# Reordered early loads, a split first projection and late weights in a fused gated-recurrence and FFN layer

## The diff under test

Block 2's x is loaded once the second half of wa has landed instead of at the start, and the first weight load is issued when the first tile of x is in instead of the second. The norm of blocks 0 and 1 runs tile by tile (statistics, root, reciprocal, normalise) instead of for both tiles at once, with one square root issued early on ScalarE. k of blocks 0 and 1 is computed as three quarters of block 0, three of block 1, then the last quarter of each, and wv comes in four pieces. The loads of wkT and wrT, which were queued with the others at the start, are issued when block 2's `xhat` transposes have landed, and when block 0's `xh2` transposes have landed; wvT follows. Multiplying `xhat` by gamma for block 2 comes behind the residual of block 0. Block 3 is staged in `xkb` instead of `stg2`, with the waits that go with it.

```diff
-PIECES = {"wk": 4, "wv": 2, ...}
+PIECES = {"wk": 4, "wv": 4, ...}
+K_PAIR = ((0, 0), (0, 1), (0, 2), (1, 0), (1, 1), (1, 2), (0, 3), (1, 3))
...
     def stage1_of(b):
-        return stg2 if b == 3 else stg1
+        return xkb if b == 3 else stg1
...
+    def nth(stage, b, j):
+        if stage == "k" and b < 2:
+            return K_PAIR.index((b, j)) + 1
+        return 4 * b + j + 1
...
         def turn(b):
-            for ti in (1, 0):
+            for ti in range(NTI):
...
-        attn_in("k", 0, None, 0, True)
+        attn_in("k", 0, None, 0, True, (0, 1, 2))
         turn(1)
         eng.wait_ge(pro_xhat, 4)
-        attn_in("k", 1, None, 0)
+        attn_in("k", 1, None, 0, False, (0, 1, 2))
+        attn_in("k", 0, None, 0, True, (3,))
+        attn_in("k", 1, None, 0, False, (3,))
         attn_in("v", 0, k_ev, 0, True)
-        attn_in("v", 1, k_ev, 4)
+        attn_in("v", 1, k_ev, 1)
...
         def pro_norm(b):                                  # VectorE
-            at = 9 * b
             for ti in range(NTI):
+                at = 11 * b + 6 * ti
                 eng.wait_ge(x_in[b][ti], 16)
-                moments(b, ti, pro_stat, at + 3 * ti)
-            eng.wait_ge(pro_stat, at + 6)
-            nc.vector.tensor_scalar(sml[:, 0:2], var, LN1_SCALE, LN1_OFF, OP.mult, OP.add).then_inc(pro_stat, 1)
-            eng.wait_ge(pro_root, b + 1)
+                moments(b, ti, pro_stat, at)
+                eng.wait_ge(pro_stat, at + 3)
+                nc.vector.tensor_scalar(sml[:, ti:ti + 1], mv[:, 2 * ti + 1:2 * ti + 2], LN1_SCALE, LN1_OFF,
+                                        OP.mult, OP.add).then_inc(pro_stat, 1)
+                eng.wait_ge(pro_root, 2 * b + ti + 1)
...
             for ti in range(NTI):                         # normalise2
                 if b > 0:
                     eng.wait_ge(xh2_in[ti], 16 * b)
-                if b == 3:
-                    eng.wait_ge(xhat_in[ti], 32)
...
+            if b == 2:                                    # shift_mix
+                for ti in range(NTI):
+                    eng.wait_ge(xhat_in[ti], 32)
...
+        nc.vector.memset(sml[:, 6:7], 1.0).then_inc(root_ok, 1)
...
         times_gate(1)
-        times_gamma(2)
         eng.wait_ge(pro_norm0, 2)
         eng.wait_ge(pro_norm1, 2)
         residual(0)
+        times_gamma(2)
         normalise2(0)
...
             elif b == 3:                                  # sums, ScalarE
-                for t in range(NTI):
-                    eng.wait_ge(xh2_in[t], 48)
+                eng.wait_ge(mm["kk"], 4)
...
+        eng.wait_ge(root_ok, 1)                           # ScalarE, ahead of pro_norm
+        nc.scalar.activation(sml[:, 7:8], sml[:, 6:7], AF.Sqrt).then_inc(root_ok, 1)
...
-        eng.wait_ge(x_in[0][1], 16)                       # GpSimd
-        for n in ("wk", "wv", "wa", "wq", "wg", "wo", "wkT", "wrT"):
+        eng.wait_ge(x_in[0][0], 16)
+        for n in ("wk", "wv", "wa", "wq", "wg", "wo"):
             load_weight(n)
         ln1(2)
+        for ti in range(NTI):
+            eng.wait_ge(xhat_in[ti], 16)
+        load_weight("wkT")
+        ln2(0)
+        for ti in range(NTI):
+            eng.wait_ge(xh2_in[ti], 16)
+        load_weight("wrT")
         eng.wait_ge(y2_done, 8)
         load_weight("wvT")
-        ln2(0)
         ln2(1)
...
         load_x(0)                                         # SyncE
         load_x(1)
+        eng.wait_ge(w_in["wa"][1], 16)
         load_x(2)
         to_xhat(2)
         to_xh2(0)
```

More of the change, by code:

```diff
@@ L23 @@
 BY_TOKEN = ("wo", "wrT", "wvT")
-PIECES = {"wk": 4, "wv": 2, "wa": 2, "wq": 2, "wg": 2, "wkT": 2, "wo": 2, "wrT": 2, "wvT": 2}
+PIECES = {"wk": 4, "wv": 4, "wa": 2, "wq": 2, "wg": 2, "wkT": 2, "wo": 2, "wrT": 2, "wvT": 2}
+K_PAIR = ((0, 0), (0, 1), (0, 2), (1, 0), (1, 1), (1, 2), (0, 3), (1, 3))
 LN1_SCALE, LN1_OFF = (D + EPS) / D, (EPS * EPS) / D
@@ L76, in build_program @@
     turned = sem("turned")
+    root_ok = sem("root_ok")
     ident_ok, pro_stat, pro_root, pro_norm0, pro_norm1, pro_xhat = (
@@ L151, in pe_program, with by_channel @@
     def pe_program(eng):
-        def by_channel(stage, b, wname, rhs, freed, freed_at, first):
-            for c in range(NCH):
+        def by_channel(stage, b, wname, rhs, freed, freed_at, first, quarters=(0, 1, 2, 3)):
+            for c in [2 * j + i for j in quarters for i in range(2)]:
                 if first and c % (NCH // PIECES[wname]) == 0:
                     eng.wait_ge(w_in[wname][c // (NCH // PIECES[wname])], 16)
-                if c % 2 == 0 and freed is not None:
+                if c % 2 == 0 and freed is k_ev:
+                    eng.wait_ge(freed, nth("k", freed_at, c // 2))
+                elif c % 2 == 0 and freed is not None:
                     eng.wait_ge(freed, freed_at + c // 2 + 1)
@@ L181, in turn @@
         def turn(b):
-            for ti in (1, 0):
+            src = stg1 if b == 0 else stg2
+            for ti in range(NTI):
                 if ti == 1:
@@ L186, in turn @@
                     eng.wait_ge(pro_norm0, b + 1)
-                src = stg1 if b == 0 else stg2
                 for c in range(NCH):
@@ L194, in channels_of, with attn_in @@
             return lambda kc: xhat_c(b, kc)
-        def attn_in(stage, b, freed, freed_at, first=False):
-            by_channel(stage, b, "w" + stage, channels_of(b), freed, freed_at, first)
+        def attn_in(stage, b, freed, freed_at, first=False, quarters=(0, 1, 2, 3)):
+            by_channel(stage, b, "w" + stage, channels_of(b), freed, freed_at, first, quarters)
         def attn_out(b, freed, freed_at, first=False):
@@ L242, in pe_program @@
                 attn_in("v", b, rv_done, 4 * (b - 2))
-            attn_in("a", b, k_ev, 4 * b)
+            attn_in("a", b, k_ev, b)
             attn_in("q", b, kv_done, 4 * b)
@@ L278, in pro_norm @@
         def pro_norm(b):
-            at = 9 * b
             for ti in range(NTI):
+                at = 11 * b + 6 * ti
                 eng.wait_ge(x_in[b][ti], 16)
-                moments(b, ti, pro_stat, at + 3 * ti)
-            eng.wait_ge(pro_stat, at + 6)
-            nc.vector.tensor_scalar(sml[:, 0:2], var, LN1_SCALE, LN1_OFF, OP.mult, OP.add).then_inc(pro_stat, 1)
-            eng.wait_ge(pro_root, b + 1)
[L287 to L291, removed]
+                moments(b, ti, pro_stat, at)
[3 more added lines that the diff above has]
+                eng.wait_ge(pro_root, 2 * b + ti + 1)
+                nc.vector.reciprocal(sml[:, 4 + ti:5 + ti], sml[:, 2 + ti:3 + ti]).then_inc(pro_stat, 1)
+                eng.wait_ge(pro_stat, at + 5)
+                if ti == 0:
+                    nc.vector.scalar_tensor_tensor(sml[:, 6:7], mv[:, 0:1], -1.0, sml[:, 4:5],
+                                                   OP.mult, OP.mult).then_inc(pro_stat, 1)
+                else:
+                    nc.vector.tensor_scalar((stg1 if b == 0 else stg2)[:, D:2 * D], x_tile(b, 1), mv[:, 2:3],
+                                            sml[:, 5:6], OP.subtract, OP.mult).then_inc(pro_norm1, 1)
         def pro_evacuate(b):
-            for i, ti in enumerate((1, 0)):
-                eng.wait_ge(turned, 2 * b + i + 1)
+            for ti in range(NTI):
+                eng.wait_ge(turned, 2 * b + ti + 1)
                 nc.vector.tensor_tensor(xhat_tile(b, ti), pro_bank(b, ti),
@@ L302, in key_value @@
                 eng.wait_ge(mm["v"], 4 * b + j + 1)
-                eng.wait_ge(k_ev, 4 * b + j + 1)
+                eng.wait_ge(k_ev, nth("k", b, j))
                 nc.vector.tensor_tensor(half(bufB(b), j), bank("v", b, j)[:, :], half(bufB(b), j),
@@ L409, in ffn_residual @@
                 nc.vector.tensor_tensor(x_half(b, j), x_half(b, j), half(fA, j), OP.add).then_inc(res2, 1)
+        nc.vector.memset(sml[:, 6:7], 1.0).then_inc(root_ok, 1)
         nc.vector.memset(xh2[:, :, 15:16], 0.0).then_inc(col_done, 1)
+        eng.wait_ge(root_ok, 2)
         eng.wait_ge(id_in, 16)
@@ L473, in pro_norm @@
         def pro_norm(b):
[L474 to L478, removed]
+            for ti in range(NTI):
+                eng.wait_ge(pro_stat, 11 * b + 6 * ti + 4)
+                nc.scalar.activation(sml[:, 2 + ti:3 + ti], sml[:, ti:ti + 1], AF.Sqrt).then_inc(pro_root, 1)
+                if ti == 0:
+                    eng.wait_ge(pro_stat, 11 * b + 6)
+                    nc.scalar.activation((stg1 if b == 0 else stg2)[:, 0:D], x_tile(b, 0), AF.Identity,
+                                         bias=sml[:, 6:7], scale=sml[:, 4:5]).then_inc(pro_norm0, 1)
         def evacuate(stage, b, func, dst, done):
@@ L483, in evacuate, with key_pair @@
                 nc.scalar.activation(half(dst, j), bank(stage, b, j)[:, :], func).then_inc(done, 1)
+        def key_pair():
+            for b, j in K_PAIR:
+                eng.wait_ge(mm["k"], nth("k", b, j))
+                nc.scalar.activation(half(bufB(b), j), bank("k", b, j)[:, :], AF.Copy).then_inc(k_ev, 1)
```

(17 more changed lines are left out.)

## The computation

```python
def attn(x):                       # x is already layer-normalised
    x = x * rsqrt(sum(x * x) + 1e-5) * gamma * 32
    q, k, v, g = x @ wq, x @ wk, x @ wv, x @ wg
    a = sigmoid(x @ wa)
    y = scan_over_time(a, k * v)   # y[t] = a[t] * y[t-1] + (k*v)[t]
    return (q * y * silu(g)) @ wo

def ffn(x):                        # x is already layer-normalised
    x_prev = x shifted by one token
    xr = mu_r * x + (1 - mu_r) * x_prev
    xk = mu_k * x + (1 - mu_k) * x_prev
    return sigmoid(xr @ W_r.T) * (relu(xk @ W_k.T) ** 2 @ W_v.T)

x = x + attn(layernorm(x))
x = x + ffn(layernorm(x))
```

## Where the time went without the edit

| what | value |
|---|---|
| median of three runs | 577.11 us (lowest 576.16) |
| profiled execution: time, span of its slowest core | 575.75 us, 574.2 us |
| TensorE matmul busy | 513.2 us, 89% of the span |
| VectorE, ScalarE, GpSimd busy | 59%, 24%, 6% |
| DMA share in the first ten of 40 slices | 7 9 9 9 9 9 9 9 9 2 tenths |
| chain that ended last, by engine | PE 77%, DMA 12%, DVE 5% |
| of it `xhat<-stg`, `W_wk<-wk` (both DMA) | 7%, 3% |
| issue of the wo load on GpSimd's queue | 16.13 us |
| median from issue to landing, `xhat<-stg` and `x_tm<-x` | 3.2 us, 4.9 us |

### One profiled run, no edit

The page is one execution under the profiler, slowest core; times in us unless marked ns, Lnnn a source line. Parts: engine busy times, 40 slices in busy tenths (PEclk is TensorE's granted clock), DMA queues, the critical chain, the costliest instruction groups (busy, mean ns, idle before and its releaser), DMA issues.

```text
span 574.2 us, 10093 instructions; the slowest of 8 cores (569.7 to 574.2 us)
## 1 busy us (share of the span) xinstructions
PE 513.2 (89%) x3854; PEld 381.4 (66%) x3872; DVE 338.1 (59%) x618; ACT 138.2 (24%) x226; POOL 32.3 (6%) x83
## 2 busy tenths in 40 slices
PE   0579999805999998999999999999999999999596
PEld 0468888304886454887488847886588748884262
DVE  3413657005998924496548845693749745895643
ACT  1110343001113034433043221513052311121020
POOL 3300010000000011100010000100010000000000
PEclk9989999956999998999999999999999999999989
DMA  7999999992120232420231005200411011000111
GB/s 227 175 170 167 170 168 169 171 152 17 38 39 1 99 85 58 128 38 1 103 83 38 1 27 148 49 1 2 147 38 38 2 73 38 1 3 1 36 75 73
DMA packets 37679, 43.72 MB, mean 76 GB/s; under 512 B 30848, under 2 KB 30976, under 8 KB 35584
## 3 DMA queue, kind: packets, MB, share of 16 engines
q0 software_dynamic: 2880, 18.88, 19.8%
q1 hardware_dynamic: 34176, 24.12, 16.5%
q10 hardware_dynamic: 576, 0.08, 0.1%
HBM read 46.22 MB, written 8.39 MB: 95 GB/s over the span
## 4 chain that ended last, share of the span: by engine, by line
PE 77%; DMA 12%; DVE 5%; issue 2%; SPq 1%; POOL 1%; ACT 1%; DVEq 0%; POOLq 0%; ACTq 0%
PE pp L160 55%; PE pp L174 22%; DMA xhat<-stg 7%; DMA W_wk<-wk 3%; DMA x_tm<-x 1%; DVE bst L348 1%; DMA xh<-stg 1%; DVE x_tm L343 1%; DVE xkb L383 1%; DVE xrb L386 1%; DVE dif L379 0%; DVE stg L362 0%; SPq L649 0%; ACT stg L483 0%; POOL W_wk L592 0%
## 5 line engine op out<-in xcount | busy, mean ns | idle before, releaser
L160 PE MATMUL pp<-xhat,W_wk 128*128 128x256 bf16 x512 | 62.5, 287 | 30.9 <-DVE x_tm L343 22.0
L483 ACT ACTIVATE fA<-pp 128x512 f32<-128x512 f32 x88 | 51.2, 595 | 147.3 <-PE pp L160 55.2
L160 PEld LDWEIGHTS pp<-xhat,W_wk 128*128 128x128 bf16 x512 | 52.3, 103 | 41.6 <-issue 32.5
L174 PE MATMUL pp<-W_wvT,stg 128*128 128x512 bf16 x249 | 57.6, 386 | 3.3 <-DVE stg L395 3.0
L160 PE MATMUL pp<-xkb,W_wkT 128*128 128x256 bf16 x448 | 52.5, 280 | 7.1 <-DVE fA L407 7.1
L160 PE MATMUL pp<-xhat,W_wv 128*128 128x256 bf16 x512 | 57.0, 273 | 0.7 <-DVE x_tm L343 0.7
L160 PE MATMUL pp<-xhat,W_wg 128*128 128x256 bf16 x512 | 57.0, 273 | 0.0
L160 PE MATMUL pp<-xhat,W_wq 128*128 128x256 bf16 x512 | 57.0, 273 | 0.0
L160 PE MATMUL pp<-xhat,W_wa 128*128 128x256 bf16 x512 | 57.0, 273 | 0.0
L160 PEld LDWEIGHTS pp<-xhat,W_wv 128*128 128x128 bf16 x512 | 50.0, 98 | 6.8 <-issue 0.9
L160 PEld LDWEIGHTS pp<-xkb,W_wkT 128*128 128x128 bf16 x448 | 44.9, 100 | 13.9 <-issue 7.6
(11 more groups left out here) (76 smaller groups left out, 451.9 us busy)
## 6 DMA issues: line engine op xcount, KB each, us to landing
x_tm<-x SPq DMA_DIRECT2D x16, 512.0 KB, 4.9
out<-x_tm SPq DMA_DIRECT2D x16, 512.0 KB, 2.7
W_wk<-wk POOLq DMA_DIRECT2D x4, 512.0 KB, 14.8
W_wv<-wv POOLq DMA_DIRECT2D x2, 1024.0 KB, 27.2
W_wa<-wa POOLq DMA_DIRECT2D x2, 1024.0 KB, 38.5
W_wq<-wq POOLq DMA_DIRECT2D x2, 1024.0 KB, 49.7
W_wg<-wg POOLq DMA_DIRECT2D x2, 1024.0 KB, 61.3
W_wo<-wo POOLq DMA_DIRECT2D x2, 1024.0 KB, 73.9
```

The source lines that it names most:

```text
L160: last = nc.tensor.matmul(bank(stage, b, c // 2)[:, (c % 2) * L:(c % 2 + 1) * L], w_col(wname, c, kc), rhs(kc), start=(kc == 0), stop=(kc ...
L174: last = nc.tensor.matmul(bank(stage, b, j)[:, :], lhs(kc, ti), w_row(wname, h, kc), start=(kc == 0), stop=(kc == NCH - 1))
L483: nc.scalar.activation(half(dst, j), bank(stage, b, j)[:, :], func).then_inc(done, 1)
```

## Measured

Faster: a run takes 5.9% less time than it did.

The changed kernel takes 541.99 us (median of four runs) against 576.63 us before on the same chip: a ratio of 0.9409, 95% interval 0.9393 to 0.9424. The profiled execution of the changed kernel took 542.27 us, with a span of 540.7 us on its slowest core against 574.2.

The account below looks back on a forecast made before the run. The prediction took TensorE to bound the kernel almost everywhere, with a few early holes; 24 us before block 2, 6.5 at the start and 3.5 for block 3's staging sum to 34, so 577 becomes 543 us, range 535 to 553.

Parts of the forecast that it names:

- The idle time in front of block 2: Before block 2's k: 22.0 us idle, 1.4 us slow k and 0.7 us more waiting all go, 24 us.
- Late weights without a new wait: wkT, wrT and wvT land near 107, 123 and 135 us, against first uses near 142, 149 and 156.
- The start: First k of blocks 0 and 1: TensorE waits less for wk, worth 5 to 8 us, taken as 6.5.
- Two causes were named: At the start: block 2's 1 MB of x no longer precedes wk; block 1's k skips waiting for wk's last quarter.
- more than 8 us is impossible: Limit on the gain at the start: wo, wanted at 99.3 us before, cannot land much before 91.
- The staging of block 3: At the second value projection: most of the 2.96 us wait and the slow start go, 3.5 of 4.4 us.
- The sum: Whole kernel: 24 + 6.5 + 3.5 = 34 us gained, so 577 becomes 543 us.
- The way to a slower kernel that the forecast named: Transposes slow by themselves: late weights land after their first uses, about 585 us; chance of slower 0.02.

## Looking back

### Why the prediction was right

**The cause.** The gain is that TensorE no longer idles in front of block 2. Before, block 2's two DMA transposes took 38.65 us, because three weight matrices that nobody needed yet were passing through the same DMA engines; TensorE stood idle for 22.0 us and then ran its next 64 matmuls in 8.53 us instead of 7.15 (granted clock 0.51 in the first 2.9 us of them, 1.00 behind). Holding these weights back until the transposes were in, and nothing else, took the kernel from 574.86 to 551.19 us; putting them back early into the changed kernel brought 25.8 us of idle time back and made it 568.77. So the other things that might have closed the gap, the earlier start and the gamma step moved behind block 0's residual, did not: both were in place there. The measured change is 34.6 us (576.63 to 541.99), of which this is about 24.

**The idle time in front of block 2, forecast to be worth 24 us: right.** The forecast had the transposes in by about 95 us, ahead of the end of the output projections; they were in by 94.6, and k of block 2 followed the projections at 108.64 without a wait. In the traces the gain is 24.4 us (28.7 us gained when v of block 2 starts, less the 4.3 that were there when the output projections ended).

**Late weights without a new wait: right, by both gates (the waits that hold the late loads back).** They landed 4 to 8 us later than forecast (about 111, 131 and 143 us against 107, 123 and 135), ahead of their uses at 143.6, 150.6 and 157.5 us. The forecast did not weigh the second gate, which holds wrT and wvT until block 0's FFN input is transposed. It carries 16 us: with wrT and wvT sent right behind wkT, these transposes took 31.33 us, k of the FFN stood still for 13.3 us and the kernel took 558.16 us instead of 541.99.

**The start, forecast 6.5 us: too large, 4.3 in the traces.** TensorE's first k started 3.9 us earlier, at 17.06 instead of 20.98, and v of the first two blocks 4.3 us earlier (4.8 on the mean of the eight cores, 36.8 instead of 41.6). Two causes were named, and the runs bear out one. The 1 MB of block 2's x ahead of the weights was worth 3.9 us: with it loaded first again the changed kernel took 545.59 us, without 541.73, on one chip. How much of this hangs on the first weight load, which is also issued earlier now (7.45 us instead of 9.21), was not tried. That k of block 1 no longer waits for the last quarter of wk was worth little: k of block 1 waits 2.16 us before and after for block 1's transposed input, and the wait for that last quarter had been 1.14 us. The forecast also held that more than 8 us is impossible, since wo could not land much before 91 us. wo's last half landed at 91.7 us, so the bound was sound, but it is not what ended the gain: wo's matmuls, at 94.82 us, waited for nothing.

**The staging of block 3, forecast 3.5 us: too small, 4.8 in the traces.** The forecast had most of the wait and slow start at the second value projection go; the wait of 2.96 us went whole, with the slow start behind it, together 4.4 us. With only the staging put back into the changed kernel, the stretch from k of block 2 to k of block 3 was 4.7 us longer, the kernel took 548.84 us (about 3 us of it in two last projections at a granted clock of 0.81, a cause not found), and ScalarE's first sum of block 3 waited again for block 2's transposes instead of for its own x.

**The sum** was 34 us and the traces give 33.5 (24.4 + 4.3 + 4.8). That it came so close is partly luck: the start brought 2.2 us less than forecast and the staging 1.3 more, and the misses nearly cancelled. That no new wait came up rests on the second gate, which the forecast did not price. The way to a slower kernel that the forecast named, transposes that are slow by themselves, is ruled out: with the way clear they landed in 3.4 and 4.8 us at this place too.

### What to carry to other kernels

A small transfer that the next stage waits for should not share the DMA engines with bulk loads that nobody needs yet (block 2's two transposes, 0.52 MB together, took 38.65 us among queued weights and 3.4 and 4.8 us once these were held back): gate the bulk load on the small one's landing, and check by its first use how late it may come. Look for every such pair, the ones with slack too: here the second one, which had cost nothing before (it was issued at 142.9 us, behind the loads, and landed in 3.2 us), was worth 16 us once TensorE no longer stood idle in front of block 2. When a gain is split over several parts of a change, take each part out by itself before crediting it.

### What the runs showed of the hardware

In three kernels transposes issued behind queued weights moved as many packets as the weights did, and so far fewer bytes, until the weights were nearly through. In the changed kernel with wrT and wvT sent right behind wkT, block 0's two transposes were issued from 106.3 us, behind the three weights (issued from 93.3, 94.4 and 97.2 us). From 112 to 131 us the DMA queues moved (packets, MB, share of 16 engines; the weights are q0, the transposes q1):
```profile
q0 software_dynamic: 430, 3.13, 98.4%
q1 hardware_dynamic: 431, 0.11, 4.2%
```
That is one packet of a transpose, of about 250 bytes, to each packet of a weight, of about 7.3 KB (0.11 MB by 431 and 3.13 MB by 430). Block 2's transposes show the same in the kernel before (550 to 552 packets from 100 to 124 us) and in the changed kernel with the weights early again (627 to 629 from 92 to 120 us). A pair is 2112 packets, and here 444 of them were through by 131 us. The even count did not last to the end: from 133 to 135 us the transposes moved 309 packets and the weights 36, from 135 to 137.7 us 1085 and 11, and the pair landed at 137.6 us, as the weights ended (137.1).

The same 80 matmuls of k behind the same 2.16 us of idle time took 8.89 us on some cores and 10.56 on others of one run. In the changed kernel's run they took 10.56 us on core 0 and 8.89 on core 4; the stretch from 28 to 32 us of these two (us, busy time and instructions of the engines, granted clock, DMA share, GB/s):
```profile
28.00:32.00 4.00, 4.00 (x26) 3.06 (x24) 0.00 (x0) 0.98 (x2) 0.00 (x0) 0.65 1.05 172
```
```profile
28.00:32.00 4.00, 4.00 (x39) 3.57 (x37) 0.00 (x0) 1.19 (x2) 0.00 (x0) 1.00 1.05 173
```
TensorE was busy throughout on both, but core 0 had a mean granted clock of 0.65 (0.50 from 28 to 30 us, 0.80 from 30 to 32, 1.00 from 32 to 34) where core 4 had 1.00, and got 26 matmuls through instead of 39. The other cores divide the same way: the 80 matmuls took 10.56 us on cores 1, 2 and 7, at 0.60 to 0.69 from 28 to 32 us, and 8.89 us on cores 3, 5 and 6, at 1.00. Why the clock falls on some cores only stays open.
